# First node stage: statistics before the edges' places, picks among tiles 0 to 7, first matrix's low half on GpSimd

### Which function is being tuned?

```python
h = maximum(layernorm(x), 0)                       # x: 10000 x 512
# two relational convolutions over 5000 edges, sorted by dst
#   out = segment_sum(norm * sum_b comp[etype, b] * (h @ basis[b])[src], dst) + bias + h @ loop_w
x = x + conv1(relu(conv0(h)))                      # 8 relations, 4 bases, 512 x 512
h = maximum(layernorm(x), 0)
# graph convolution with self loops, weights 1/sqrt(deg[src] * deg[dst]) of the out-degrees
x = x + relu(segment_sum(norm * (h @ W.T + b)[src], dst))
```

### What was edited?

VectorE clears the padding rows of the x ring in four memsets (ScalarE did it in one), and each slot's load follows its own. The constants are loaded behind the first two slots. The edges' places are computed at step -1 of pass A instead of ahead of it, the tiles' relations at step 2, and the scaling of `comp` at step 1. The picks move from steps -4 to 3 of VectorE to steps 0 to 6, and on TensorE they follow the products 1 to 7; the third operation of a pick goes to GpSimd. The records are taken in the first step of the next round. GpSimd makes the low half of the first matrix, by a scaling and a subtraction. ScalarE loads its root table at the start. The semaphores' declarations are left out here.

```diff
@@ -415,8 +417,12 @@
         node_q = [g[:, words:words + CH] for g in deg_space]
         node_t = [g[:, words + CH:words + 2 * CH] for g in deg_space]
         assert words + 2 * CH <= GT * D and CHUNKS == 2 * (ET // U - 2)
-        mask = act[0:EP, 0, 0:R * EC]
-        run = act[0:EP, 1, 0:R * EC]
+        free_at = 2 * (jbytes + rbytes)
+        mask = edge_ring[0:EP, free_at:free_at + R * EC]
+        run = edge_ring[0:EP, free_at + R * EC:free_at + 2 * R * EC]
+        last_rel = edge_ring[:, free_at:free_at + ET * R].rearrange("p (t r) -> p t r", t=ET)
+        assert free_at + 2 * R * EC <= 2 * MS * WIDE
+        scaled = rel_w[:, 0:2 * KC * D].bitcast(F32).rearrange("p (c d) -> p c d", c=KC)
         mask3 = mask.rearrange("p (r c) -> p r c", r=R)
         run3 = run.rearrange("p (r c) -> p r c", r=R)
 
@@ -453,12 +459,14 @@
                 sp.dma_start(edge_i[0:EP, n, :], a.rearrange("(p c) -> p c", c=EC)).then_inc(edges_in, 16)
             sp.dma_start(edge_w[0:EP, :], weight.rearrange("(p c) -> p c", c=EC)).then_inc(edges_in, 16)
             sp.dma_start(raw[0], loop0.rearrange("(c p) d -> p c d", p=P)).then_inc(loops_in[0], 16)
-            for n, a in enumerate((comp0, comp1)):
-                sp.dma_start(comp[n][:, :], a.rearrange("(o r) b -> o (r b)", o=1).to_broadcast([P, R * B]))\
-                  .then_inc(consts_in, 16)
-            for n, a in enumerate((bias0, bias1, bias2)):
-                sp.dma_start(bias[n][:, :], a.rearrange("(o d) -> o d", o=1).to_broadcast([P, D]))\
-                  .then_inc(consts_in, 16)
+            def load_constants():
+
+                for n, a in enumerate((comp0, comp1)):
+                    sp.dma_start(comp[n][:, :], a.rearrange("(o r) b -> o (r b)", o=1).to_broadcast([P, R * B]))\
+                      .then_inc(consts_in, 16)
+                for n, a in enumerate((bias0, bias1, bias2)):
+                    sp.dma_start(bias[n][:, :], a.rearrange("(o d) -> o d", o=1).to_broadcast([P, D]))\
+                      .then_inc(consts_in, 16)
 
             def load(ring, arrived, parts, table, width, i, s):
 
@@ -515,10 +523,12 @@
                 sp.wait_ge(split_lo, 1 + KC)
                 sp.dma_start(raw[0], w2t.rearrange("(c p) d -> p c d", p=P)).then_inc(loops_in[2], 16)
 
+            for s in range(XS):
+                sp.wait_ge(ring_cleared, s + 1)
+                load_a(0, s)
+                if s == XS // 2 - 1:
+                    load_constants()
             sp.wait_ge(cleared, 1)
-            sp.wait_ge(ring_cleared, 1)
-            for s in range(XS):
-                load_a(0, s)
             sp.dma_start(raw[1], loop1.rearrange("(c p) d -> p c d", p=P)).then_inc(loops_in[1], 16)
             for b in range(B):
                 sp.dma_start(basis[:, b, :, :], basis0[b].rearrange("(c p) d -> p c d", p=P))\
@@ -619,10 +629,19 @@
                                base=0, pattern=[[-1, P]], channel_multiplier=1).then_inc(pool_const, 1)
             pool.affine_select(out=before[:, :], in_=ones[:, :], compare_op=ALU.is_gt, fill=0.0,
                                base=0, pattern=[[1, P]], channel_multiplier=-1).then_inc(pool_const, 1)
+            pool.wait_ge(loops_in[0], 16)
+            pool.tensor_scalar(scaled, raw[0], SCALE, None, ALU.mult).then_inc(loop_scaled, 1)
+            pool.wait_ge(split_hi, 1)
+            pool.wait_ge(loop_scaled, 1)
+            pool.tensor_tensor(node_w[0][:, 1, :, :], scaled, node_w[0][:, 0, :, :], ALU.subtract).then_inc(split_lo, 1)
+            for n in range(CHUNKS):
+                pool.wait_ge(picked, 2 * n + 1)
+                values = edge_f[0:EP, :, n * CH:(n + 1) * CH].rearrange("p f c -> p c f")
+                pool.tensor_tensor(hotR[n % 2][:, :, 0:3, :],
+                                   hotR[n % 2][:, :, 3, :].unsqueeze(2).to_broadcast([EP, CH, 3, ET]),
+                                   values.unsqueeze(3).to_broadcast([EP, CH, 3, ET]), ALU.mult)\
+                    .then_inc(picked_values, 1)
             pool.wait_ge(recorded, 1)
-            pool.affine_select(out=earlier, in_=ones[:, :], compare_op=ALU.is_gt, fill=0.0,
-                               base=0, pattern=[[-1, P]], channel_multiplier=1).then_inc(pool_const, 1)
-            pool.wait_ge(pool_const, 7)
 
             def hold(condition, value):
 
@@ -734,6 +753,10 @@
 
             for k in range(U):
                 weigh(1, k)
+                if k == 0:
+                    pool.affine_select(out=earlier, in_=ones[:, :], compare_op=ALU.is_gt, fill=0.0,
+                                       base=0, pattern=[[-1, P]], channel_multiplier=1).then_inc(pool_const, 1)
+                    pool.wait_ge(pool_const, 7)
             with pool.Fori(2, R + 1) as i:
                 for k in range(U):
                     weigh(i, k)
@@ -831,11 +854,10 @@
                   .then_inc(split_hi, 1)
 
 
-            sc.wait_ge(cleared, 1)
-            ring_rows = xring[96:P, :, :, :].rearrange("p s g d -> p (s g d)")
-            sc.activation(ring_rows, zeros[96:P, 0:1].to_broadcast([P - 96, XS * GT * WIDE]), ACT.Copy)\
-              .then_inc(ring_cleared, 1)
+            sc.wait_ge(setup, 1)
+            sc.activation(std[:, 0:1], eps[:, :], ACT.Sqrt).then_inc(roots_loaded, 1)
             split_high_of_matrix(0, slice(0, KC), 0)
+            sc.wait_ge(roots_loaded, 1)
 
             def std_unit(pp, n, col, width):
 
@@ -884,7 +906,9 @@
                 m = 2 * (i - 1) + part
                 if b == 1 and part == 0 and isinstance(i, int) and i == 1:
                     sc.wait_ge(basis_in[0], 16 * B)
+                    sc.wait_ge(comp_scaled, 2)
                     sc.wait_ge(split_lo, 1 + KC)
+                    sc.wait_ge(picked_used, CHUNKS)
                 if not isinstance(m, int) or m > 0:
                     if b % 2:
                         hold_any(bases_added, 4 * m - (2, 0)[b // 2])
@@ -1015,7 +1039,6 @@
                     sc.wait_ge(deg_added, 1 + CHUNKS)
                     sc.activation(dis[:, :], dis[:, :], ACT.Sqrt).then_inc(deg_std, 1)
 
-            sc.wait_ge(comp_scaled, 2)
             step_a, step_b, step_c, step_d, step_f, step_z = (
                 lambda i, k, step=step, pp=pp: step(pp, i, k)
                 for step, pp in ((node_step, A), (edge_step, Bp), (node_step, C), (edge_step, Dp),
@@ -1043,6 +1066,8 @@
             v.sem_inc(crossed, SG)
             link(v.memset(eps[:, :], EPS))
             v.memset(dis[:, :], 1.0).then_inc(deg_added, 1)
+            for s in range(XS):
+                v.memset(xring[96:P, s, :, :], 0.0).then_inc(ring_cleared, 1)
             v.wait_ge(pool_const, 6)
             v.tensor_copy(iota[:, :], iota_i[:, :]).then_inc(setup, 1)
             done[0] += 1
@@ -1081,25 +1106,27 @@
             link(v.tensor_tensor(counts[:, 4, :], counts[:, 3, :], counts[:, 2, :], ALU.subtract))
             link(v.scalar_tensor_tensor(out=counts[:, 5, :], in0=counts[:, 4, :], scalar=float(P),
                                         in1=psZ[:, 0, 0:R], op0=ALU.mult, op1=ALU.add))
-            link(v.tensor_tensor(run3, run3, counts[0:EP, 5, :].unsqueeze(2).to_broadcast([EP, R, EC]), ALU.add))
-            link(v.tensor_tensor(mask3, mask3, run3, ALU.mult))
-            link(v.tensor_reduce(place[0:EP, 0, :], mask3.rearrange("p r c -> p c r"), AX_X, ALU.add))
-            link(v.tensor_scalar(place_i[0:EP, 0, :], place[0:EP, 0, :], -1.0, None, ALU.add))
-            link(v.tensor_scalar(place_i[0:EP, 1, :], place_i[0:EP, 0, :], 7, None, ALU.arith_shift_right))
-            link(v.tensor_scalar(place_i[0:EP, 2, :], place_i[0:EP, 0, :], P - 1, None, ALU.bitwise_and))
-            v.tensor_copy(place[0:EP, 1:3, :], place_i[0:EP, 1:3, :]).then_inc(placed, 1)
-
-            link(v.tensor_copy(edge_f[0:EP, 2, :], edge_w[0:EP, :]))
-
-
-            last_rel = act[:, 0, 0:ET * R].rearrange("p (t r) -> p t r", t=ET)
-            link(v.tensor_tensor(last_rel, counts[:, 3, :].unsqueeze(1).to_broadcast([P, ET, R]),
-                                 iota[:, 0:ET].unsqueeze(2).to_broadcast([P, ET, R]), ALU.is_le))
-            link(v.tensor_reduce(flag[:, 0, :], last_rel, AX_X, ALU.add))
-            v.tensor_scalar(tile_rel[:, :], flag[:, 0, :], float(R - 1), None, ALU.min).then_inc(graph_ready, 1)
-
-            split_low_of_matrix(0, slice(0, KC), 1)
-            v.wait_ge(placed, 1)
+            def place_edges():
+
+                link(v.tensor_tensor(run3, run3, counts[0:EP, 5, :].unsqueeze(2).to_broadcast([EP, R, EC]), ALU.add))
+                link(v.tensor_tensor(mask3, mask3, run3, ALU.mult))
+                link(v.tensor_reduce(place[0:EP, 0, :], mask3.rearrange("p r c -> p c r"), AX_X, ALU.add))
+                link(v.tensor_scalar(place_i[0:EP, 0, :], place[0:EP, 0, :], -1.0, None, ALU.add))
+                link(v.tensor_scalar(place_i[0:EP, 1, :], place_i[0:EP, 0, :], 7, None, ALU.arith_shift_right))
```

(58 more changed lines are left out.)

### Where does the old version spend its time?

One profiled execution on the slowest core, in us unless ns is written; L12 is line 12 of the kernel. 1 busy time (PEld: TensorE's weight loads), 2 busy tenths in 40 slices (PEclk: granted clock), 3 DMA queues, 4 the chain that ended last, 5 costly groups with the idle time before them and its releaser, 6 DMA issues.

```text
span 1364.9 us, 26414 instructions
## 1 busy us (share of the span) xinstructions
PE 1214.3 (89%) x6504; PEld 644.4 (47%) x6505; DVE 975.7 (71%) x2161; ACT 831.0 (61%) x1401; POOL 904.2 (66%) x725
## 2 busy tenths in 40 slices
PE   4999999989999959999999999998455549999997
PEld 3655555545455525555555455554112225555554
DVE  7899989977778615888886566663666627777774
ACT  4478787857666613444443555554555528888886
POOL 0067778746666553777777466665588648888887
PEclk9999999999999979999999999999777769999999
DMA  8777777777888656787787576776699956888873
GB/s 274 255 234 230 230 247 231 246 265 147 164 167 189 125 125 214 245 251 240 242 254 254 141 128 124 129 135 92 128 215 205 173 157 215 254 266 256 256 251 98
DMA packets 120986, 274.80 MB, mean 201 GB/s; under 512 B 12944, under 2 KB 12944, under 8 KB 120926
## 3 DMA queue, kind: packets, MB, share of 16 engines
q1 hardware_dynamic: 90462, 202.50, 46.4%
q0 software_dynamic: 30464, 71.58, 28.9%
HBM read 152.37 MB, written 121.66 MB: 201 GB/s over the span
## 4 chain that ended last, share of the span: by engine, by line
PE 53%; issue 13%; DVE 12%; DMA 10%; ACT 5%; POOL 4%; SPq 1%; DVEq 1%; ACTq 0%; POOLq 0%
PE psZ L1506 39%; DMA acc<-oring 5%; PE psZ L1594 4%; PE psT L1544 4%; PE psT L1582 3%; POOL acc L796 3%; DMA xring<-acc,edge_ring 2%; DVE edge_ring L1291 2%; DVE nmean L1313 2%; DVE oring L1365 2%; ACT edge_ring L893 1%; PE psS L1494 1%; SPq L467 1%; ACT actT L851 1%; DMA acc<-edge_ring,index 1%
## 5 line engine op out<-in xcount | busy, mean ns | idle before, releaser
L1506 PE MATMUL psZ<-node_w,actT 128*128 128x512 f16 x2880 | 664.9, 381 | 8.5 <-DVE actT L1321 6.3
L1506 PEld LDWEIGHTS psZ<-node_w,actT 128*128 128x128 f16 x2880 | 280.6, 98 | 304.4 <-DVE actT L1321 12.2
L851 ACT ACTIVATE actT<-psT 128x512 f16<-128x512 f32 x336 | 199.0, 592 | 242.3 <-PE psT L1544 226.5
L1324 DVE TENSOR_TENSOR actT<-psT,actT 128x512 f16<-128x512 f32 x256 | 176.3, 689 | 202.1 <-ACT actT L851 202.0
L1506 PE MATMUL psZ<-rel_w,actT 128*128 x1152 | 267.5, 382 | 6.1 <-ACT edge_ring L962 4.2
L654 POOL DMA_INDIRECT acc<-edge_ring,index x96 | 155.6, 1621 | 135.6 <-ACT edge_ring L962 71.0
L1506 PEld LDWEIGHTS psZ<-rel_w,actT 128*128 128x128 f16 x1152 | 110.6, 98 | 125.2 <-issue 14.7
L962 ACT ACTIVATE edge_ring<-psZ 128x512 f32<-128x512 f32 x96 | 57.3, 597 | 144.1 <-PE psZ L1594 111.4
L1620 PE MATMUL psZ<-combined,basis 128*128 128x512 f16 x160 | 54.7, 505 | 54.8 <-DVE combined L1419 38.6
L1321 DVE SCALAR_TENSOR_TENSOR actT<-psT,actT 128x512 f16<-128x512 f32 x80 | 54.8, 685 | 60.1 <-ACT actT L851 59.4
L759 POOL TENSOR_TENSOR gring<-gring,bias 128x1024 f32<-128x1024 f32 x40 | 94.8, 2371 | 3.8 <-DMA acc<-edge_ring,index 3.6
(11 more groups left out here) (181 smaller groups left out, 2121.5 us busy)
## 6 DMA issues: line engine op xcount, KB each, us to landing
rel_w<-acc SPq DMA_DIRECT2D x60, 516.0 KB, 4.9
acc<-zeros SPq DMA_DIRECT2D x41, 516.0 KB, 4.8
acc<-oring SPq DMA_DIRECT2D x40, 516.0 KB, 5.4
acc<-oring SPq DMA_DIRECT2D x40, 512.0 KB, 2.8
xring<-acc SPq DMA_DIRECT2D x40, 512.0 KB
xring<-in_x SPq DMA_DIRECT2D x40, 448.0 KB
gring<-in_x SPq DMA_DIRECT2D x40, 448.0 KB
gring<-acc SPq DMA_DIRECT2D x20, 516.0 KB, 5.2
```

Source lines behind the costliest of these rows:

```text
L851: sc.activation(actT[:, k % 2, 0, :], psT[:, k % 2, :], ACT.Relu if pp is C else ACT.Copy)\
L1324: ins = v.tensor_tensor(actT[:, s, 1, :], psT[:, s, :], actT[:, s, 0, :], ALU.subtract)
L1506: last = pe.matmul(psZ[:, k % ZS, :], actT[:, s, part, c * P:(c + 1) * P], weights(half, c), start=(c == 0 and part == 0 and half == 0), s ...
```

### How fast was the old version?

| what | value |
|---|---|
| time, median of 3 runs | 1370.91 us (1368.7 to 1372.34) |
| profiled execution | 1366.67 us, span 1364.9 us |
| mean granted TensorE clock | 0.954 |
| busy: PE, DVE, ACT, POOL | 1214.3, 975.7, 831.0, 904.2 us |
| 0 to 16 us: busy PE, DVE, ACT, POOL | 1.02, 10.45, 6.83, 1.92 us |
| 27 to 56 us | 29.00, 24.21, 11.12, 0.48 us |
| 86 to 113 us | 26.72, 24.69, 22.06, 20.65 us |
| DMA share, 16 to 27 us and 86 to 113 us | 1.05, 0.74 |
| high half of the first matrix (ACT, L830) | starts at 7.49 us, 1.91 us |

### What was expected?

Bound first by a serial chain on VectorE, then by TensorE. First product 10.4 us earlier, less 4.9 for three picks and some 2.5 of delays, leaves about 3 us to the end: 1367.7 us, range 1364.5 to 1372.

### Did it help?

The kernel needs nearly the same time, 0.49% more.

The changed kernel takes 1375.92 us (1372.76 to 1384.76, 14 runs) against 1370.55 us (1367.27 to 1376.11, 14 runs) of the kernel before. The ratio is 1.0049, with a 95% interval of 1.0032 to 1.0065: some 4 to 9 us slower, 6.7 by the ratio. It is not the quotient of the two medians, which is 1.0039 and lies within the interval. The ratios further down leave out three executions that ran in a slower state (1386.61 and 1414.83 us of the kernel before, 3289.24 us of a variant). The profiled execution took 1375.78 us, its span was 1374.0 us and its mean granted clock 0.953 (before 0.954).

A forecast was written before the change was run, and what follows sets the result against it.

The forecast's parts named there:

- ready by 15 to 17: GpSimd's low half of the first matrix: two passes over 2048 columns at up to 2.4 ns a column from 7.5 us.
- counts were put at 11.5 us: Relations' counts on VectorE, known at 9.66 us before: some 1.9 us later because of the four memsets.
- strongest rival: VectorE slowed by GpSimd's multiplies and extra places, later record holding the weighing back: near 1374 us; slower was given 0.13.
- The memsets: Four memsets of 1032 columns on VectorE ahead of the counts: some 1.07 us each, by 0.16 us for 120 columns.
- forecast 17.5: TensorE's first product, after statistics, root, scaling, transposes and splitting: at about 17.5 us, 10.4 us earlier than 27.85.
- the shift at the ninth and tenth tile persists: Ninth product from 60.73 to near 57.7 us; steady loop and later stages untouched, so about 3 us to the end.
- 3 us left at the ninth product: Of 10.4 us, three picks take 4.9; of the 5.5 left, places, GpSimd's pick part and later record cost some 2.5.
- The later record: Before the first spread: with the places and GpSimd's part in the first pick, it costs TensorE some 2.5 us.
- no stage behind is held by DMA: Stages behind the steady loop: untouched and none held by DMA, so the shift of about 3 us should persist.

### Why was the prediction wrong?

The forecast was 1367.7 us, a gain of 3 us, with a range up to 1372; the changed kernel took 1375.92 against 1370.55 us, a ratio of 1.0049 (1.0032 to 1.0065).

**The main cause.** GpSimd's two long operations for the first matrix's low half (5.39 and 4.28 us) held up two copies of 8 columns on VectorE, which took 5.20 and 3.90 us instead of 0.17 each. They stand in the serial chain of the relations' counts, which now comes ahead of all statistics, so the first statistics came 8.8 us later than they needed to. With the low half back on VectorE and nothing else undone, the ratio to the kernel before fell from 1.0049 to 1.0005 (0.9993 to 1.0018), and the ninth product started at 59.00 us instead of 67.47; with the low half on GpSimd as the only change to the kernel before, the ratio was 1.0033 (1.0018 to 1.0047).

**The step that failed** is the one that gave GpSimd's low half a finishing time ("ready by 15 to 17") and no effect on VectorE, whose counts were put at 11.5 us. The low half was ready at 18.05 us, only 1 us late, but the counts at 20.44, 8.9 us late. The forecast did name VectorE slowed by GpSimd as its strongest rival, ending near 1374 us, but for GpSimd's multiplies in the picks (the one-hot matrices of the first tiles). That rival's time came close to the measured one by luck: the multiplies, its main part, cost TensorE nothing. With them back on VectorE the ratio stayed at 1.0049, and TensorE took the same 38.90 us from the second product to the tenth.

**How the hold-up works.** An operation of VectorE that begins while a GpSimd operation runs can last until that one ends. Held were copies, a shift of integers, a scan and operations with two operands in SBUF; statistics and reciprocals were not (0.68 and 0.16 us during a multiply of 1.94 us). With GpSimd's work cut into pieces of 256 columns the copies took 0.23 and 0.32 us, and the ratio was 1.0023 (1.0008 to 1.0039). The Trainium skill, page "SBUF — State Buffer", section "Who interferes with whom", says that the two engines share a pair of SBUF ports under an exclusive lock, held for the whole instruction, and that VectorE needs it for two SBUF inputs (against a GpSimd operation that reads SBUF) or for copies and scalar operations in a two-port mode. By that rule, the traces agree: 5.20 us against 0.17 for the copy, 0.68 us as ever for the statistics with their one input. In which mode the copies ran, no trace shows.

**What was right, and what was missed besides.** The memsets were sized at 1.07 us each and came 1.09 apart, though the row named for it (0.16 us for 120 columns) scales to 1.38 us for 1032. Without GpSimd's low half the counts came at 11.7 us (forecast 11.5), but the first product at 20.48, 3 us behind the forecast 17.5. TensorE transposes the second tile ahead of the first product and runs those first transposes in 1.1 us each instead of 0.44, and in this run it did not start before VectorE had done the low half at 17.02; the forecast had left these out. The forecast that the shift at the ninth and tenth tile persists held to the end of the first node pass, with the other sign: 7.9 us at the tenth product, 7.9 at the last transposes of the pass, and 6.7 us in the time by the ratio.

**Why the rest of the change gains nothing.** With the low half back on VectorE the time was only that of before (1363.26 against 1363.81 us; the interval of the ratio allows a gain of 1 us at most), where the forecast had 3 us left at the ninth product. Of the lead of 7.2 us at the first product, 3 x 1.63 = 4.9 go to the three picks that had been done before it and now follow it, and 1.3 to the first product, whose first half runs at half pace (3.87 us to the next transposes instead of 2.59); 0.5 come back, as the kernel before waits that much between its first and ninth product. That leaves 1.57 us at the ninth. The later record (the edges' data in their new order) then costs 1.1: TensorE waits 0.83 us for GpSimd's copy of it, and 0.46 us are left at the tenth. At the 79th tile the lead is 1.23 us, and at the 80th, the last, it is gone: there TensorE waits 1.24 us, behind statistics of VectorE that wait 2.46 us for rows gathered by DMA, against 0.52 in the kernel before. So the forecast's premise that no stage behind is held by DMA did not hold in this trace. This sum is read from the traces; no run took its parts away one by one.

### What carries over to other kernels?

Moving work from VectorE to GpSimd takes it off VectorE only if nothing short and urgent begins there meanwhile: in this kernel a long GpSimd operation turned a copy of 0.17 us into one of 5. Keep such work out of serial chains, or cut it into pieces, which here bounded each hold-up by one piece but made GpSimd's own work 2.1 us longer. And where an engine's first useful work is brought forward, count what that engine already did in the gap: TensorE's three picks there were free and became 4.9 us of the path.

### What was unexpected of the hardware?

GpSimd's scaling with one input took longer than its subtraction with two: 5.39 us against 4.05 to 4.28 for 2048 columns, 2.6 against 2.0 to 2.1 ns a column. VectorE made the whole low half in one operation of 2.26 to 2.29 us. The Trainium skill, page "GPSIMD Engine Reference", calls one-input elementwise work on GpSimd roughly line-rate, in its section "Engine selection"; this measurement differs, and it decides.

TensorE's first product in the changed kernel took 4.98 us for 12 matmuls, 0.42 us each, and the next product 2.59 us, 0.22 each. That is about a factor of two, as between the clock's two levels of 1.2 and 2.4 GHz. Ahead of the first product the engine had done two groups of transposes of 1.1 us with idle time between. The view of busy time by stretches gives the granted clock of 28 to 33 us as 1.00 all the same. The trace's first record of the clock begins only at 32.70 us, just where the pace doubles, and the view counts a stretch without a record as 1.00. So a slow first product is to be read from its length:

```profile
28.00:33.00 5.00, 5.00 (x15) 1.88 (x13) 4.64 (x14) 1.41 (x2) 1.45 (x1) 1.00 1.05 392
```

(Columns: stretch, length, busy us of PE, PEld, DVE, ACT and POOL with counts, granted clock, DMA share, GB/s.)

With the low half back on VectorE, VectorE caught up with the loads: the statistics of the ninth tile waited 1.90 us for its rows, until 40.06 us. The kernel before began them at 45.70 without such a wait. It cost TensorE next to nothing: VectorE was busy from there on, and TensorE's wait for the record at the tenth tile was 0.83 us, against 0.72 in the changed kernel, where VectorE had no such wait. A start much earlier still would meet this load next.
